# A gated recurrence with a channel mix: the r product as a split product in three of eight steps, with a new order of the work

## What was changed

Steps with index 4, 5 and 6 (the fifth to the seventh) run the r product split in three passes. For them VectorE makes the r mix twice, once in float32 and once written as fp32r (`r_high`), and GpSimd subtracts the second from the first (`r_low`); `wr` gets its own rounded part (ScalarE) and remainder (GpSimd). Ten matmuls on the identity stand ahead of the first logits. GpSimd does the second half of the first gating before it adds the bias to the first tokens. For the last two tiles the scale is applied as a subtraction of the mean and a product by the reciprocal deviation, on VectorE for both, so that two of GpSimd's four small operations per tile go. The lists of all engines are ordered anew from about the third step on.

```diff
@@ -15,6 +15,7 @@
 FIRST, LAST = 0, STEPS - 1
 NATIVE_ATTN = (0, 1)
 WIDE_LOGITS = (0, 1)
+R_SPLIT = (4, 5, 6)
 X_BUFS, XT_BUFS, ROW_BUFS = 5, 4, 3
...
@@ -59,6 +60,8 @@
         wout_lo = sb("wout_lo", [P, HALVES, C], F32R)
         wk_hi = sb("wk_hi", [P, HALVES, C], F32R)
         wk_lo = sb("wk_lo", [P, HALVES, C], F32R)
+        wr_hi = sb("wr_hi", [P, HALVES, C], F32R)
+        wr_lo = sb("wr_lo", [P, HALVES, C], F32R)
 
...
-        norm_tile = [sb(f"norm_tile{k}", [P, 4]) for k in range(2)]
+        norm_tile = [sb(f"norm_tile{k}", [P, 2]) for k in range(2)]
...
         mixed_r = [sb(f"mixed_r{b}", [P, HALVES, GROUP]) for b in range(2)]
+        mixed_r_hi = sb("mixed_r_hi", [P, HALVES, GROUP], F32R)
+        mixed_r_lo = sb("mixed_r_lo", [P, HALVES, GROUP], F32R)
         mixed_k = sb("mixed_k", [P, HALVES, GROUP])
...
@@ -248,7 +255,7 @@
             gp = nc.gpsimd
 
             def weight_low(n):
-                w, w_hi, w_lo = ((wout, wout_hi, wout_lo), (wk, wk_hi, wk_lo))[n]
+                w, w_hi, w_lo = ((wout, wout_hi, wout_lo), (wk, wk_hi, wk_lo), (wr, wr_hi, wr_lo))[n]
                 pool.wait_ge(s_high[n], 1)
                 gp.tensor_tensor(flat(w_lo), flat(w), flat(w_hi).bitcast(F32), ALU.subtract).then_inc(s_low[n], 1)
@@ -291,6 +298,13 @@
                 pool.wait_ge(s_hidden_hi, upto(s - len(NATIVE_ATTN), n + 1))
                 gp.tensor_tensor(hidden_lo[s % 2][part], hidden[s % 2][part], hidden_hi[s % 2][part].bitcast(F32),
                                  ALU.subtract).then_inc(s_hidden_lo, 1)
+
+            def r_low(s, h):
+                pool.wait_ge(s_mix[1], upto(s, h + 1))
+                pool.wait_ge(s_r_hi, upto(R_SPLIT.index(s), h + 1))
+                if s - 1 in R_SPLIT:
+                    pool.wait_ge(s_r, upto(s - 1))
+                gp.tensor_tensor(mixed_r_lo[:, h, :], mixed_r[s % 2][:, h, :], mixed_r_hi[:, h, :].bitcast(F32), ALU.subtract).then_inc(s_r_lo, 1)
...
@@ -326,15 +340,11 @@
                 small(1, s, slice(0, 2) if p is None else slice(p, p + 1), 3 * s, True)
 
             def small2_tile(k):
-                n, m = norm_tile[k - 2], moments[k - 2]
-                signal = s_small_tile[k - 2]
+                n = norm_tile[k - 2]
                 pool.wait_ge(s_stats_tile[k - 2], 2)
-                gp.tensor_scalar(n[:, 1:2], m[:, 1:2], 1.0, EPS, ALU.mult, ALU.add).then_inc(signal, 1)
-                gp.tensor_scalar(n[:, 0:1], m[:, 0:1], -1.0, 0.0, ALU.mult, ALU.add).then_inc(signal, 1)
-                pool.wait_ge(signal, 2)
-                gp.tensor_tensor(n[:, 2:3], n[:, 1:2], minus_half[:, 0:1], ALU.pow).then_inc(signal, 1)
-                pool.wait_ge(signal, 3)
-                gp.tensor_tensor(n[:, 3:4], n[:, 0:1], n[:, 2:3], ALU.mult).then_inc(s_ln_tile[k - 2], 1)
+                gp.tensor_scalar(n[:, 0:1], moments[k - 2][:, 1:2], 1.0, EPS, ALU.mult, ALU.add).then_inc(s_small_tile[k - 2], 1)
+                pool.wait_ge(s_small_tile[k - 2], 1)
+                gp.tensor_tensor(n[:, 1:2], n[:, 0:1], minus_half[:, 0:1], ALU.pow).then_inc(s_ln_tile[k - 2], 1)
...
                              pattern=[[-1, P]], channel_multiplier=1).then_inc(s_ident, 1)
             gp.memset(minus_half[:, :], -0.5).then_inc(s_const, 1)
             pool.wait_ge(s_const, 2)
-            bias_rows(); bias_first(0); gated(0, 1); bias_first(1); add_bias(1); small1(0, 0); gated(1, 0)
+            bias_rows(); gated(0, 1); bias_first(0); bias_first(1); add_bias(1); small1(0, 0); gated(1, 0)
             gated(1, 1); small1(0, 1); weight_low(0); add_bias(2); gated(2, 0); gated(2, 1); hid_low(2, 0)
-            hid_low(2, 1); small1(1); gated(3, 0); add_bias(3); gated(3, 1); res2(0, 0); hid_low(3, 0)
-            hid_low(3, 1); weight_low(1); small1(2); gated(4, 0); gated(4, 1); res2(0, 1); add_bias(4)
-            hid_low(4, 0); hid_low(4, 1); small2(0); small1(3); gated(5, 0); gated(5, 1); res2(1, 0)
-            hid_low(5, 0); add_bias(5); res2(1, 1); hid_low(5, 1); small1(4); gated(6, 0); add_bias(6)
-            gated(6, 1); res2(2, 0); hid_low(6, 0); add_bias(7); small2(1); gated(7, 0); res2(2, 1); gated(7, 1)
-            hid_low(6, 1); small1(5); res2(3, 0); small2(2); hid_low(7, 0); res2(3, 1); small1(6); res2(4, 0)
-            hid_low(7, 1); small1(7, 0); small2(3); res2(4, 1); small1(7, 1); res2(5, 0); small2(4); res2(5, 1)
-            res2(6, 0); small2(5); res2(6, 1); small2(6); small2(7, 0); small2_tile(2); small2_tile(3)
+            hid_low(2, 1); small1(1); gated(3, 0); gated(3, 1); weight_low(1); add_bias(3); add_bias(4)
+            hid_low(3, 0); hid_low(3, 1); res2(0, 0); small1(2); gated(4, 0); gated(4, 1); add_bias(5)
+            res2(0, 1); weight_low(2); hid_low(4, 0); hid_low(4, 1); small1(3); gated(5, 0); add_bias(6)
+            gated(5, 1); res2(1, 0); res2(1, 1); hid_low(5, 0); hid_low(5, 1); small2(0); gated(6, 0); small1(4)
+            res2(2, 0); add_bias(7); gated(6, 1); res2(2, 1); small2(1); hid_low(6, 0); hid_low(6, 1)
+            r_low(4, 0); small1(5); r_low(4, 1); res2(3, 0); gated(7, 0); gated(7, 1); res2(3, 1); small2(2)
+            hid_low(7, 0); r_low(5, 0); small1(6); r_low(5, 1); res2(4, 0); small2(3); res2(4, 1); hid_low(7, 1)
+            small1(7, 0); r_low(6, 0); r_low(6, 1); small1(7, 1); small2(4); res2(5, 0); res2(5, 1); res2(6, 0)
+            small2(5); res2(6, 1); small2(6); small2(7, 0); small2_tile(2); small2_tile(3)
...
             def weight_high(n):
-                w, w_hi, loaded = ((wout, wout_hi, s_wout), (wk, wk_hi, s_wk))[n]
+                w, w_hi, loaded = ((wout, wout_hi, s_wout), (wk, wk_hi, s_wk), (wr, wr_hi, s_wr))[n]
...
-                if n < 2:
-                    act.wait_ge(s_ln[1], upto(s, 1))
-                    scale, bias_col = m[:, 2, n:n + 1], m[:, 3, n:n + 1]
-                else:
-                    act.wait_ge(s_ln_tile[n - 2], 1)
-                    scale, bias_col = norm_tile[n - 2][:, 2:3], norm_tile[n - 2][:, 3:4]
-                sc.activation(o[:, n, :], o[:, n, :], ACT.Identity, scale=scale, bias=bias_col).then_inc(s_last_norm2[n], 1)
+                act.wait_ge(s_ln[1], upto(s, 1))
+                sc.activation(o[:, n, :], o[:, n, :], ACT.Identity, scale=m[:, 2, n:n + 1], bias=m[:, 3, n:n + 1]).then_inc(s_last_norm2[n], 1)
...
-            gate_all(3); decay(3); sig_r(0, 0); norm1(1, 0); norm1(1, 1); gate_cols(4); relu(0, 1); shift(1, 0)
...
+            norm2(1, 0); sig_r(4, 0); norm2(1, 1); shift(5, 0); relu(4, 0); hid_high(7, 0); relu(4, 1)
+            sig_r(4, 1); square(4, 0); square(4, 1); shift(5, 1); mixed_high(5, 0); norm2(2, 0); norm2(2, 1)
+            norm1(6, 0); carry(6); mixed_high(5, 1); norm1(6, 1); carry(7); hid_high(7, 1); sig_r(5, 0)
+            sig_r(5, 1); shift(6, 0); shift(6, 1); relu(5, 0); relu(5, 1); square(5, 0); square(5, 1)
+            mixed_high(6, 0); norm2(3, 0); mixed_high(6, 1); norm2(3, 1); norm1(7, 0); sig_r(6, 0); norm1(7, 2)
+            shift(7, 0); sig_r(6, 1); relu(6, 0); relu(6, 1); mixed_high(7, 0); square(6, 0); square(6, 1)
+            shift(7, 1); norm2(4, 0); relu(7, 0); mixed_high(7, 1); norm2(4, 1); square(7, 0); sig_r(7, 0)
+            norm2(5, 0); relu(7, 1); square(7, 1); norm2(5, 1); sig_r(7, 1); norm2(6, 0); norm2(6, 1)
+            norm2(7, 0); norm2(7, 1)
...
@@ -614,6 +620,15 @@
                                                   in1=w[:, n, i, 0:GROUP], op0=ALU.mult, op1=ALU.add)
                 last.then_inc(s_mix[n], 1)
 
+            def r_high(s, h):
+
+                dve.wait_ge(s_shift, upto(s, h + 1))
+                if s - 1 in R_SPLIT:
+                    dve.wait_ge(s_r, upto(s - 1))
+                    dve.wait_ge(s_r_lo, upto(R_SPLIT.index(s) - 1))
+                v.scalar_tensor_tensor(out=mixed_r_hi[:, h, :], in0=y_bank[h][:, :], scalar=mu[:, 2 + h:3 + h],
+                                       in1=shifted[s % 2][:, 1, h, 0:GROUP], op0=ALU.mult, op1=ALU.add).then_inc(s_r_hi, 1)
+
...
             def norm2(s, k):
                 dve.wait_ge(s_ln_tile[k - 2], 1)
-                n, o = norm_tile[k - 2], o_tok[s % ROW_BUFS][:, k, :]
-                v.tensor_scalar(o, o, n[:, 2:3], n[:, 3:4], ALU.mult, ALU.add).then_inc(s_last_norm2[k], 1)
+                o = o_tok[s % ROW_BUFS][:, k, :]
+                v.tensor_scalar(o, o, moments[k - 2][:, 0:1], norm_tile[k - 2][:, 1:2], ALU.subtract, ALU.mult).then_inc(s_last_norm2[k], 1)
...
-            mixed_low(3, 1); scan(6, 0); dot(7, 1); stats2(1, 1); scan(6, 1); stats2(2, 0); res1(5, 0)
-            mix(4, 1, 0); mix(4, 0, 0); mix(4, 1, 1); mixed_low(4, 0); gate_v(2, 1); mix(4, 0, 1); stats1(5, 0)
-            res1(5, 1); stats1(5, 1); stats2(2, 1); mixed_low(4, 1); scan(7, 0); gate_v(3, 0); scan(7, 1)
-            res1(6, 0); stats2(3, 0); stats1(6, 0); gate_v(3, 1); mix(5, 1, 0); mix(5, 0, 0); res1(6, 1)
-            mix(5, 1, 1); mixed_low(5, 0); mix(5, 0, 1); stats1(6, 1); mixed_low(5, 1); stats2(3, 1)
```

(103 more changed lines are left out.)

## The computation

```python
x = L0_attn_x                                   # (2, 2048, 256), float32
# gated recurrence over time, then a projection
g = sigmoid(einsum('bld,d->bl', x, Wg[0]) + bg[0])
h_t = (1 - g_t) * h_(t-1) + g_t * x_t            # a scan over l
attn = einsum('bld,ed->ble', H, Wout) + bout
x = layernorm(x + attn)
# channel mix, x_prev is x one token earlier
xr = mu_r * x + (1 - mu_r) * x_prev
xk = mu_k * x + (1 - mu_k) * x_prev
r = sigmoid(einsum('btc,dc->btd', xr, W_r))
k = einsum('btc,dc->btd', xk, W_k)
out = r * einsum('btc,dc->btd', square(relu(k)), W_v)
return layernorm(x + out)
```

## Where the time went without the edit

| what | value |
| --- | --- |
| time, median of 3 runs | 138.23 us (138.12 to 138.75) |
| profiled execution: its own time, its span | 137.84 us, 135.9 us |
| TensorE busy (matmul) | 122.8 us, 90% of the span |
| VectorE busy | 106.5 us, 78% |
| ScalarE busy | 103.8 us, 76% |
| GpSimd busy | 94.7 us, 70% |
| r product, one native 128x128 by 128x256 matmul (L813) | 379 ns, 128 of them |
| mix on VectorE, 128x512 (L613) | 746 ns |
| remainder of the hidden state on GpSimd, 128x512 (L292) | 1331 ns |
| granted TensorE clock, mean | 0.991 of full speed |

### One profiled run, no edit

One profiled execution on the slowest core, in us unless ns is written; L12 is line 12 of the kernel. 1 busy time (PEld: TensorE's weight loads), 2 busy tenths in 40 slices (PEclk: granted clock), 3 DMA queues, 4 the chain that ended last, 5 costly groups with the idle time before them and its releaser, 6 DMA issues.

```text
span 135.9 us, 2324 instructions
## 1 busy us (share of the span) xinstructions
PE 122.8 (90%) x678; PEld 108.0 (79%) x678; DVE 106.5 (78%) x203; ACT 103.8 (76%) x208; POOL 94.7 (70%) x140
## 2 busy tenths in 40 slices
PE   0689969999999999999999999999999999999900
PEld 0377859889998899889988988899888888989800
DVE  0084999999988997989999689949748977685761
ACT  3040676986987997979897796998879979959770
POOL 2059799779899998965799498851686338356662
PEclk9999999999999999999999999999999999999996
DMA  3799999994951080008044804000400030404444
GB/s 99 193 377 357 360 276 357 335 292 179 204 194 69 0 154 5 0 0 154 5 77 81 153 2 154 0 5 6 148 0 0 25 134 0 154 0 154 150 147 171
DMA packets 13324, 17.58 MB, mean 129 GB/s; under 512 B 768, under 2 KB 10624, under 8 KB 13312
## 3 DMA queue, kind: packets, MB, share of 16 engines
q1 hardware_dynamic: 12016, 13.63, 29.3%
q0 software_dynamic: 1008, 3.67, 14.2%
q10 hardware_dynamic: 288, 0.13, 0.7%
HBM read 9.57 MB, written 4.19 MB: 101 GB/s over the span
## 4 chain that ended last, share of the span: by engine, by line
PE 79%; DMA 5%; DVE 5%; POOL 5%; issue 2%; SPq 1%; POOLq 0%; DVEq 0%
PE y_bank L813 20%; PE v_bank L824 19%; PE attn_bank L748 15%; PE k_bank L777 8%; DMA x_tok<-x 5%; PE k_bank L800 4%; PE y_bank L766 4%; PE k_bank L787 3%; PE k_bank L795 2%; PE gate_bank L730 2%; DVE hidden L569 2%; PE y_bank L763 1%; POOL gx L279 1%; POOL gx L285 1%; POOL norm_tile L335 1%
## 5 line engine op out<-in xcount | busy, mean ns | idle before, releaser
L813 PE MATMUL y_bank<-wr,mixed_r 128*128 128x256 f32 x128 | 30.1, 379 | 0.0
L824 PE MATMUL v_bank<-wv,k_act 128*128 128x256 f32 x120 | 28.4, 379 | 0.0
L813 PEld LDWEIGHTS y_bank<-wr,mixed_r 128*128 128x128 f32 x128 | 23.6, 190 | 3.1
L319 POOL TENSOR_TENSOR o_tok<-o_tok,y_tok 128x512 f32<-128x512 f32 x14 | 18.5, 1321 | 9.7 <-DVE o_tok L631 9.5
L824 PEld LDWEIGHTS v_bank<-wv,k_act 128*128 128x128 f32 x120 | 22.0, 190 | 2.5
L285 POOL TENSOR_TENSOR gx<-x_chan,gate_wide 128x512 f32<-128x512 f32 x14 | 18.6, 1362 | 1.7 <-ACT gate_wide L384 1.7
L435 ACT ACTIVATE shifted<-y_bank,one_minus_mu 128x512 f32<-128x512 f32 x24 | 15.1, 685 | 4.1 <-PE y_bank L766 4.1
L292 POOL TENSOR_TENSOR hidden_lo<-hidden,hidden_hi 128x512 fp32r<-128x512 f32 x12 | 15.8, 1331 | 3.4 <-ACT hidden_hi L400 3.4
L304 POOL TENSOR_TENSOR norm<-norm,minus_half 128x4 f32<-128x4 f32 (+1 forms) x18 | 16.8, 936 | 1.5
L569 DVE TENSOR_TENSOR_SCAN hidden<-gate_bank,hidden,gx 128x512 f32<-128x512 f32 x12 | 15.2, 1275 | 0.7 <-issue 0.5
L478 ACT ACTIVATE o_tok<-o_tok,norm 128x256 f32<-128x256 f32 x28 | 15.3, 609 | 0.0
(11 more groups left out here) (98 smaller groups left out, 275.0 us busy)
## 6 DMA issues: line engine op xcount, KB each, us to landing
x_tok<-x SPq DMA_DIRECT2D x8, 512.0 KB, 8.9
x_chan<-xT SPq DMA_DIRECT2D x7, 512.0 KB, 9.5
x_tok<-bias_tiles POOLq DMA_DIRECT2D x7, 512.0 KB, 4.8
out<-o_tok SPq DMA_DIRECT2D x7, 512.0 KB, 3.0
x_chan<-xT SPq DMA_DIRECT2D x2, 256.0 KB, 4.7
wout<-WoutT SPq DMA_DIRECT2D x1, 256.0 KB, 6.2
wk<-WkT SPq DMA_DIRECT2D x1, 256.0 KB, 8.4
wr<-WrT SPq DMA_DIRECT2D x1, 256.0 KB, 8.7
```

Of the source, the lines that this page charges most:

```text
L319: gp.tensor_tensor(pair(o_tok[s % ROW_BUFS], p), pair(o_tok[s % ROW_BUFS], p), pair(y_tok[s % ROW_BUFS], p), ALU.add).then_inc(s_res2, 1)
L813: last = t.matmul(y_bank[p][:, (k % 2) * C:(k % 2 + 1) * C], mixed_r[s % 2][:, h, k * P:(k + 1) * P], wr[:, h, :], start=(h == 0), stop=(h ...
L824: last = t.matmul(v_bank[:, (k % 2) * C:(k % 2 + 1) * C], k_act[s % 2][:, h, k * P:(k + 1) * P], wv[:, h, :], start=(h == 0), stop=(h == H ...
```

## Timing with the edit

Run time went down by 0.96%.

| | before | after |
| --- | --- | --- |
| time, median of 5 runs | 138.23 us (138.12 to 138.75) | 137.12 us (136.94 to 137.34) |
| ratio, 95% interval | | 0.9904 (0.9876 to 0.9932) |
| profiled execution: time, span | 137.84, 135.9 us | 136.94, 134.9 us |
| first product of the full stretch starts | 20.47 us | 20.13 us |
| last product ends | 129.33 us | 129.13 us |

The change makes the kernel 1.1 us faster, where 2.6 us were forecast. The surprise is the stretch between the first and the last product: TensorE has 1.7 us less to do in it, and it is no shorter. In this pair of profiles the whole difference stands ahead of the stretch (0.3 us) and behind it (0.8 us); the experiments say how much of that the change made.

What follows compares the result with a forecast made beforehand. TensorE was taken to set the time, full from 30 to 120 us. Products 1.8, minus 0.3 given back, plus start 0.6 and end 0.5, made 2.6 us: 138.2 becomes 135.6 us, range 134.6 to 137.3 us.

Steps and rivals of the forecast that it cites:

- The term of the products: Middle, steps 4 to 6: six r half-products at 1.43 us split instead of 1.73 us native save 1.8 us.
- The term given back: Middle: the r product also waits for two more stages, second mix and remainder; 0.3 us allowed as loss.
- The term of the start: Start: second scan no longer waits 1.88 us for GpSimd's gating; fourth step's token load limits the gain to 0.6 us.
- The term of the end: End: two small operations leave the last tile's chain, 0.28 us and about 0.2 us, counted as 0.5 us.
- The strongest way to the other side: From the fourth step: late GpSimd remainders, added VectorE mixes idle TensorE half a microsecond per step, about 139.0 us; slower overall 0.06.

## Looking back

### Why the prediction was right or wrong

**The outcome.** Faster, 137.1 us, inside the forecast range of 134.6 to 137.3 us; but the gain is 1.1 us (ratio 0.9904, 0.9876 to 0.9932) where 2.6 us were forecast as the likeliest. The main cause of the gain is the split of r: with native passes and all else of the change kept, the kernel took 138.8 us, ratio 1.0060 (1.0039 to 1.0081). The shortfall has two causes: the new order of the work, which the split needs, costs 1.2 us where 0.3 us were given back, and the new start and tail, counted at 1.1 us, give nothing in time (0.9998) and 0.4 us in the span. Products, order, and start with tail come to 1.7 - 1.2 + 0.4 = 0.9 us with the split by TensorE's stretch and start and tail by the span, and to 2.2 - 1.2 + 0.0 = 1.0 us by the times. That the time stayed in the range, 0.2 us from its slow end, owes something to the width of the range: three of its four terms were too favourable.

**The term of the products, 1.8 us: right.** It came from eight native matmuls at 1.73 us against twelve split ones at 1.43 us, six times. With only this undone, the time rose by 1.6%, 2.2 us (1.7 to 2.6), and the full stretch of TensorE grew by 1.69 us.

**The term given back, 0.3 us: the step that failed.** It was set for the two stages that r now waits for, and it was mis-sized. With the split left out and the new order kept, the kernel took 139.2 us (ratio 1.0087); with the old order and the same start and tail, 137.9 us (0.9998). The difference, 1.2 us (0.7 to 1.8), is what the order costs; TensorE's stretch grew by 1.40 us. In the old order TensorE had no pause from 20 to 128 us. In the new one it has three, ended by ScalarE: 0.42 us for the squares of step 4 (steps counted from 0), 0.52 us for a sigmoid that must read `y_bank` before the next transposes write it, 0.61 us for the squares of step 5. The last two stay when the added work of VectorE and GpSimd is removed, so it is not the load. It is how much independent work stands between a product and the operation of another engine whose result is wanted next: between the k and v products of step 5 stand only 1.43 us of `attn`, and relu and squares take 2.1 us. Split and order together are a small difference of two large terms, and where it falls isn't settled: against the kernel with start and tail alone the changed kernel is faster by 1.3 us (0.8 to 1.8) in time and 0.6 us in mean span, but by only 0.10 us in TensorE's stretch, in one profile of each.

**Why such an order at all.** Put into the old order, the split made the kernel 140.7 us. TensorE then waited 4.2 us in three pieces for the remainder of the r mix. The new order fills that time with other products, and these are then missing elsewhere; this is the price of the split, paid in another place. A cheaper order may exist; none was tried. With the two waits for squares, 1.03 us, taken away, TensorE's stretch became only 0.48 us shorter, since the remainder of r then came just 0.05 us before TensorE was free to use it, and 0.33 us were lost there and 0.22 us at the same place of the next step.

**The term of the start, 0.6 us: too large, since another load set the limit.** The prediction moved the second half of the first gating ahead of the bias on GpSimd and took as the limit the load of the fourth step's tokens. The start of TensorE's stretch came 0.2 to 0.3 us earlier. The gating did move, from 10.77 to 8.95 us, and the statistics of the first tokens were ready at 13.83 us, 1.0 us sooner. But VectorE then stood before its next operation, on the third step's tokens, until these had landed. In the changed kernel:

```profile
14.82 0.42 DVE L534 CUSTOM_DVE_ANT_0 dot_terms<-x_tok,wg_bank 128x256 f32<-128x256 f32 x1 [0.99 <-DMA x_tok<-x]
...
17.54 2.45 DVE L575 TENSOR_TENSOR_SCAN hidden<-gate_bank,hidden,gx 128x512 f32<-128x512 f32 x2
```

From 14.82 us on VectorE works without a pause up to the scan that the first product of the stretch needs. Before the change it reached the same operation at 14.75 us without a wait, and the scan began at 17.80 us. In all six profiles with the new start VectorE waits there for the load, 0.9 to 1.3 us, until 14.82 to 15.31 us, and the first product starts 5.30 to 5.31 us after that wait ends. So the landing of this load sets the start, and it also makes the spread of 0.5 us between these profiles (20.13 to 20.62 us). GpSimd wasn't the limit: it began the normalization of the first tokens 0.35 us after their statistics, and its two gatings for the scan (15.67 to 18.19 us) were each done before VectorE came to use them.

**The term of the end, 0.5 us: right in its chain, but the chain is not the limit.** The last operation finished 1.0 us sooner after the last product (3.38 instead of 4.38 us). With start and tail alone changed the time was the same, 0.9998 (0.9976 to 1.0019), and with the tail alone 1.0014 (0.9988 to 1.0040). The mean spans were shorter, by 0.40 us (0.16 to 0.64) and by 0.14 us (-0.15 to 0.43); in these two kernels 0.3 us more than before lie outside the span, and no run shows why. So the tail by itself gave between nothing and 0.4 us of the span. The prediction followed the chain through the small operations and left out what runs beside them: 1 MB of stores leaves in the last four to five microseconds, which at the 346 GB/s measured is 3.0 us from about 131 us on. In the profile of the kernel before:

```profile
131.00:132.00 1.00, 0.00 (x0) 0.00 (x0) 0.49 (x2) 0.34 (x2) 0.84 (x3) 1.00 0.84 292
132.00:133.00 1.00, 0.00 (x0) 0.00 (x0) 0.00 (x0) 0.44 (x1) 0.83 (x3) 1.00 1.01 345
133.00:134.00 1.00, 0.00 (x0) 0.00 (x0) 0.41 (x1) 0.00 (x0) 0.19 (x1) 0.67 0.82 281
134.00:135.00 1.00, 0.00 (x0) 0.00 (x0) 0.00 (x0) 0.00 (x0) 0.00 (x0) 0.50 0.35 126
```

The last column is GB/s, the one before it the share of the DMA engines that is busy. At the full rate these bytes would be through at about 134.2 us, and they were at about 134.4 us: 0.2 us is an estimate, from these rows, of what earlier last operations can give. The Trainium skill, in "DMA: Bandwidth & Descriptors", section Specifications, gives about 358 GB/s as the limit of HBM for one core. The stores here stay just under it, with 344 to 352 GB/s in the fullest microsecond at the end of each profile, but the loads of the kernel before moved 381 GB/s from 8 to 9 us, so as a limit for this core the figure isn't borne out. In profiles with one and the same tail, the time from the last product to the end was 5.77 to 6.72 us, so how much of the 0.8 us that the profile of after shows there is due to the tail can't be told from it.

**The strongest way to the other side** was lateness of GpSimd with `attn` and r waiting for it, 139.0 us. It did not happen in the changed kernel. With the split in the old order, 140.7 us, TensorE did wait for GpSimd, but before two of the three r products GpSimd itself had waited, once for 1.30 us for VectorE's mix: the way from the mix to the product was too long there, more than GpSimd was too busy.

### What to carry to other kernels

On an engine that is full, a product made shorter is worth its time only if the operands of the next are ready: before counting the gain, take for each product the latency of the stages that it waits for, and ask what independent work is left to stand in it. Undo the work and the order separately: here the one gave about 2 us and the other took 1.2 us, and the total alone shows neither. At the end of a kernel, look at the DMA share before shortening small operations; if the stores run at full rate, what must come earlier is their first byte, not the last operation (no run here tried that). At the start of a kernel, find the last load that the chain waits for: work moved ahead of it only waits at it. And where an experiment shows no difference in time, compare the spans too: here 0.4 us of gain in the span went with 0.3 us of loss outside it.

### What the runs showed of the hardware

A pause of TensorE costs more than its length, at full granted clock: eight native matmuls end 1.97 us after their start behind a pause of 0.2 or 0.4 us, and 1.73 us after the end of the product ahead of them in a full queue, where they overlap it by 0.16 us. An operand that is ready just before TensorE is free still costs something: with a remainder ready 0.05 us ahead 0.33 us were lost, with one ready 0.21 us ahead 0.22 us, and with one ready 0.36 us ahead, in the changed kernel, nothing. The second mix, written as fp32r, costs VectorE the same as the float32 one, 0.74 to 0.75 us for 128x512.
